# Routed attention on one Trainium2 core: VectorE's maximum of the scores and its selection of the heads' weights change places

## The chip, the cores and the metric

One core of a Trainium2 chip runs the whole program as one launch. The metric is the device time of that launch in microseconds; of the kernel before, three runs gave 4586.84, 4591.37 and 4593.23 us, so the median is 4591.37 us. Engines are named as in the profile: PE is TensorE, DVE is VectorE, ACT is ScalarE, POOL is GpSimd, SP the queue that issues most of the DMAs.

## The reference, cut to what matters

Four stages work on 64 samples of 113 tokens with 256 channels: a state-space mixer, a *routed attention*, a grouped attention and a mixture of experts. The change lies in the routed attention alone:

```
dist = softmax(mean over tokens(x @ Wr + br));  top_vals, top_idx = top_k(dist, 4)   # per sample, of 16 heads
g    = softmax of the sparse distribution, at the 4 chosen heads
Qk, Kk, Vk = (x @ W + b)[chosen heads] * g                                            # 64 channels a head
out  = softmax(Qk @ Kk.T / 8) @ Vk ;  h = h + concat(out) @ Wo + bo
```

So each sample picks 4 of 16 heads, with a gate each, and only these are projected.

## The kernel before, in words

`routed_phase` normalises all samples (lines 936 to 969), chooses heads (`route`, line 979), and then runs `routed_attention` (lines 1056 to 1268), which is the place of the change. It works one sample at a time, in a software pipeline of seven stages: SEL, QKV, SC, EX, TR, O, OUT are 0 to 6 (line 1100). In step i an engine does stage k for sample i - k. `in_steps` (line 773) writes the first 8 steps out, then a hardware loop of 7 rounds with 8 steps each, then the last steps. Each engine works through its own list of stages, strictly in the order of the list, and waits on semaphores of the others.

What DVE does in a step, in the order of before (line 1213):

- `inverse` (L1202), sample i-3: waits for ACT's exponentials of that sample (`a_ex`), then a reciprocal of the row sums, 113x4 (L1205).
- `residual` (L1207), sample i-6: waits for the output projection, adds it to `h` (L1211).
- `select` (L1174), sample i: for each of 4 heads it loads the head's number from SBUF into a register (`value_load`, L1179), multiplies that head's Q, K and V weights by the gate into `wsel`, 128x384 (L1180), and its bias into `bsel` (L1183).
- `highest` (L1195), sample i-2: waits for the scores (`t_sc`), takes the maximum of each row of the 113x452 scores in PSUM (L1197), waits for itself, and writes the negated, scaled maximum `neg` (L1200).
- `biased` (L1188), sample i-1: waits for the Q and K projection, adds the bias into `qk` (L1192).

What PE does in a step (line 1268): output projection of i-6 (L1265), weighted sum of i-5 (L1257), transposition of the weights of i-4 (L1248), scores of i-2 (L1240), projection of i-1 into `pqk` (L1226) and `pv` (L1232). The scores wait for `qk` of their sample (`d_qk`, from `biased`) and, because the score tile `psc` has one buffer, for the exponentials of the sample before (`a_ex`). The projection waits for `select` of its sample.

What ACT does (line 1170): four exponentials of i-3 with their row sums (L1152), which wait for `neg`; the biased output of i-5 (L1166), the copy of the transposed weights of i-4 (L1159), and the copy of V of i-1 (L1144), which waits for PE's `pv`. POOL (line 1137) copies the current input (L1124), multiplies the weights of i-3 by the reciprocal (L1129) and adds the output bias of i-5 (L1135).

SP loads `h` eight samples ahead and stores it back behind `residual`; its lists are not touched.

Of the kernel before, what the change touches and what calls it, by code (L numbers as in the profile page):

```python
# [772 lines left out]
def in_steps(eng, stages, items, lead, unroll=4, base=0):  # L773


    tail = max(lag for lag, _ in stages)

    def step(i, t):
        for lag, work in stages:
            if not isinstance(i, int) or 0 <= i - lag < items:  # L780
                work(i + (base - lag), (t - lag) % unroll)

    for i in range(lead):
        step(i, i % unroll)
    with eng.Fori(0, (items - lead) // unroll) as m:
        for t in range(unroll):
            step(unroll * m + (lead + t), t)
    for i in range(items, items + tail):
        step(i, i % unroll)


def wait(eng, sem, value):

    if not isinstance(value, int) or value > 0:
        eng.wait_ge(sem, value)
# [260 lines left out]
def routed_attention(nc, m, ctx, idf, xnt, wqkv, bcol, wo, bo, picks, heads, h_in, h_out):  # L1056
    A = ACTIVE
    UNROLL = 8
# [40 lines left out]
    N = SAMPLES  # L1099
    SEL, QKV, SC, EX, TR, O, OUT = range(7)  # L1100
    LEAD = 8
# [4 lines left out]
    @block.sync  # L1106
    def _(sp):
        def load(s, t):
            wait(sp, stored[t], 32 * (s // UNROLL) if isinstance(s, int) else (s - t) * 4)
            copy_rows(sp, h[t], h_in[bass.ds(s, 1), :, :].rearrange("s t d -> (s t) d"), loaded[t])  # L1110

        def store(s, t):
            sp.wait_ge(d_h, s + 1)
            copy_rows(sp, h_out[bass.ds(s, 1), :, :].rearrange("s t d -> (s t) d"), h[t], stored[t])

        in_steps(sp, [(OUT + 1, store), (SC, load)], N, LEAD, UNROLL)
        for t in range(UNROLL):
            sp.wait_ge(stored[t], 32 * (N // UNROLL))
# [53 lines left out]
    @block.vector  # L1172
    def _(dve):
        def select(s, t):  # L1174
            wait(dve, t_qkv, (s - 1) * 2)
            wait(dve, a_ot, s - 7)
            for a in range(A):
                rows = slice(DH * (a % 2), DH * (a % 2) + DH)
                head = dve.value_load(heads[0:1, bass.ds(s, 1), a:a + 1].rearrange("p s a -> p (s a)"), min_val=0, max_val=HEADS - 1)  # L1179
                dve.tensor_scalar(wsel[t % 2][:, :, :, a, :],  # L1180
                                  wqkv[:, :, bass.ds(head, 1), :].rearrange("p k h (x d) -> p k (h x) d", x=3),
                                  picks[:, bass.ds(s, 1), a:a + 1].rearrange("p s a -> p (s a)"), None, ALU.mult)
                ins = dve.tensor_scalar(bsel[rows, t, :, a // 2],  # L1183
                                        bcol[rows, bass.ds(head, 1), :].rearrange("p h x -> p (h x)"),
                                        picks[rows, bass.ds(s, 1), a:a + 1].rearrange("p s a -> p (s a)"), None, ALU.mult)
            ins.then_inc(d_sel, 1)

        def biased(s, t):  # L1188
            dve.wait_ge(t_qkv, s * 2 + 1)
            wait(dve, t_sc, s - 1)  # L1190
            bias = bsel[:, t, 0:2, :].rearrange("p x k -> p (x k)")
            dve.tensor_tensor(qk[t % 2][:], pqk[t % 2][:, 0:C].rearrange("p (c t) -> p c t", c=4),  # L1192
                              bias.unsqueeze(2).to_broadcast([P, 4, T]), ALU.add).then_inc(d_qk, 1)

        def highest(s, t):  # L1195
            dve.wait_ge(t_sc, s + 1)
            dve.tensor_reduce(top[0:T, :].rearrange("p (x y) -> p x y", x=2), scored, AX_X, ALU.max).then_inc(d_mx, 1)  # L1197
            dve.wait_ge(d_mx, s + 1)
            wait(dve, a_ex, s - 1)
            dve.tensor_scalar(neg[t % 2][0:T, :], top[0:T, :], -DH ** -0.5, None, ALU.mult).then_inc(d_neg, 1)  # L1200

        def inverse(s, t):  # L1202
            dve.wait_ge(a_ex, s + 1)
            wait(dve, g_pn, s - 1)
            dve.reciprocal(rec[t % 2][0:T, :], tot[t % 2][0:T, :]).then_inc(d_rec, 1)  # L1205

        def residual(s, t):  # L1207
            dve.wait_ge(g_bo, s + 1)
            dve.wait_ge(t_out, s + 1)
            tile = h[t][0:T, :]  # L1210
            dve.tensor_tensor(tile, tile, pout[0:T, 0:D], ALU.add).then_inc(d_h, 1)  # L1211

        in_steps(dve, [(EX, inverse), (OUT, residual), (SEL, select), (SC, highest), (QKV, biased)], N, LEAD, UNROLL)

    @block.tensor
    def _(pe):
# [1018 lines left out]
```

## Time and profile before

| | before |
|---|---|
| median of 3 runs | 4591.37 us (4586.84 to 4593.23) |
| the profiled execution's own time | 4583.86 us |
| its span | 4582.1 us |
| busy: PE / DVE / POOL / ACT | 3674.0 / 2992.7 / 2418.8 / 1973.0 us |
| routed attention, in the trace | about 2213 to 2722 us, 64 samples |
| mean granted TensorE clock | 0.89 |

A share of busy time is an average over four stages with different limits; this change is to be read from the timeline of its own stage. The time that one step takes is read from one reciprocal (L1205) to the next, since DVE issues one in each step. In a row of the timeline the first two numbers are start and duration, and the bracket at its end is the idle time of that engine just before, with what ended it. "issue" there means that the engine waited for nothing that the profile shows, such as its own sequencer with register work, a load of a register or a branch.

### The profile page before, as it was taken

To read this page: it belongs to the slowest core of one execution; us is meant where nothing else is said; L and a number is where in the kernel's file an instruction comes from. 1 tells how busy PE (TensorE), PEld (TensorE's weight loads), DVE (VectorE), ACT (ScalarE), POOL (GpSimd) and SP (SyncE) were. 2 spreads that over 40 slices of the span, in tenths; PEclk is the share of its full clock that TensorE was granted. 3 is DMA by queue.
4 is the path that set the end of the run, shared out by engine and by line. 5 is a ranking of instruction groups with operands and counts; after the bars stand their busy time and mean duration, and the time that the engine had idled before them with its cause. 6 is when DMAs were issued, how large, how long until landed. Compare 5 with 4: busy or idle time off the path is not lost. (4 is left out here: it accounts for less than half of the span.)

```text
span 4582.1 us, 58665 instructions
## 1 busy us (share of the span) xinstructions
PE 3674.0 (80%) x17806; PEld 2248.7 (49%) x17806; DVE 2992.7 (65%) x3876; ACT 1973.0 (43%) x3772; POOL 2418.8 (53%) x1778
## 2 busy tenths in 40 slices
PE   4788878877777888766788865999999995498990
PEld 2344434433333444335666653666666664366660
DVE  2988998989988899895566665666665655200112
ACT  4666666666666666641233331333333342221210
POOL 4777777777777777772222223444444432730225
PEclk8999999989989999996788876999999996599995
DMA  2000000000000000003011022000000002442656
GB/s 68 14 22 22 22 22 19 11 22 22 18 18 22 22 22 13 9 8 97 22 29 31 29 62 57 20 27 23 27 23 27 24 29 62 150 165 94 177 143 147
DMA packets 167141, 211.06 MB, mean 46 GB/s; under 512 B 15472, under 2 KB 151344, under 8 KB 166640
## 3 DMA queue, kind: packets, MB, share of 16 engines
q1 hardware_dynamic: 153424, 171.00, 12.3%
q0 software_dynamic: 12288, 33.57, 3.0%
q10 hardware_dynamic: 1184, 3.58, 0.2%
q8 instruction: 109, 1.79, 0.2%
q14 instruction: 136, 1.11, 0.1%
HBM read 137.52 MB, written 70.58 MB: 45 GB/s over the span
## 5 line engine op out<-in xcount | busy, mean ns | idle before, releaser
L340 POOL TENSOR_TENSOR m_dbu<-m_du,m_bs 128x904 f32<-128x904 f32 x512 | 1080.0, 2120 | 281.7 <-DVE m_hs L552 274.7
L552 DVE TENSOR_TENSOR_SCAN m_hs<-m_da,m_dbu 128x904 f32<-128x904 f32 x512 | 1041.8, 2035 | 78.6 <-ACT m_da L484 62.1
L674 PE MATMUL m_py<-m_hs,idf 128*128 128x452 f32 x2048 | 949.4, 589 | 1.2 <-DVE m_hs L565 1.2
L484 ACT ACTIVATE m_da<-m_delta,m_nega 128x448 f32<-128x448 f32 x1024 | 604.9, 627 | 206.2 <-DVE m_hs L552 195.3
L565 DVE TENSOR_TENSOR m_hs<-m_hs,m_pc 128x904 f32<-128x904 f32 x512 | 560.9, 1095 | 66.7 <-PE m_pc L665 51.8
L674 PEld LDWEIGHTS m_py<-m_hs,idf 128*128 128x128 f32 x2048 | 421.6, 207 | 261.8 <-issue 240.4
L1447 POOL TENSOR_TENSOR ga_pr<-ga_pr,ga_rec 113x1808 f32<-113x1808 f32 x64 | 205.5, 3211 | 558.2 <-DVE ga_rec L1522 558.2
L665 PE MATMUL m_pc<-m_bc,m_sel 96*128 96x452 bf16 x512 | 195.2, 381 | 264.5 <-DVE m_hs L565 264.4
L2100 DVE COPY ex_ans<-ex_pd 128x512 f32<-128x512 f32 x32 | 22.1, 692 | 461.0 <-PE ex_pd L2153 461.0
L1518 DVE TENSOR_REDUCE ga_tot<-ga_pr 113x16 f32<-113x1808 f32 x64 | 130.3, 2036 | 295.3 <-ACT ga_pr L1463 295.3
L1470 ACT ACTIVATE ga_prt<-ga_ptr 113x452 f32<-113x452 f32 x256 | 140.1, 547 | 328.4 <-PE ga_ptr L1600 324.3
L665 PEld LDWEIGHTS m_pc<-m_bc,m_sel 96*128 96x128 bf16 x512 | 50.3, 98 | 437.5 <-DVE m_hs L565 418.3
L473 ACT ACTIVATE m_bs<-m_pp 128x452 f32<-128x452 f32 x256 | 139.6, 545 | 239.9 <-PE m_pp L661 239.9
L1621 PE MATMUL ga_px<-ga_wo,ga_ot 128*113 128x256 f32 x1024 | 236.5, 384 | 0.6 <-ACT ga_ot L1477 0.6
L2142 PE MATMUL ex_pu<-ex_xt,e_wi 128*128 128x512 f32 x512 | 227.5, 603 | 2.3 <-ACT ex_xt L2083 2.3
L2153 PE MATMUL ex_pd<-e_wo,ex_hid 128*128 128x256 f32 x1024 | 225.0, 380 | 1.4 <-ACT ex_hid L2088 1.4
L630 PE MATMUL m_pp<-m_xnt,m_w 128*128 128x452 f32 x512 | 218.1, 548 | 5.8 <-ACT m_upad L405 2.9
L2088 ACT ACTIVATE ex_hid<-ex_pu 128x512 f32<-128x512 f32 x128 | 76.4, 597 | 337.1 <-PE ex_pu L2142 337.1
L1542 PE MATMUL ga_px<-g_xnt,ga_wq 128*128 (+1 forms) x512 | 211.6, 557 | 12.3 <-DVE ga_qm L1494 7.5
L661 PE MATMUL m_pp<-m_bc,m_sel 96*128 96x452 bf16 x256 | 103.7, 405 | 137.1 <-ACT m_bs L473 68.4
L1180 DVE TENSOR_SCALAR ra_wsel<-r_wqkv,r_picks 128x384 f32 x256 | 137.4, 537 | 108.8 <-issue 71.8
L2153 PEld LDWEIGHTS ex_pd<-e_wo,ex_hid 128*128 128x128 f32 x1024 | 193.2, 190 | 30.0 <-ACT ex_hid L2088 3.0
(264 smaller groups left out, 6805.1 us busy)
## 6 DMA issues: line engine op xcount, KB each, us to landing
e_wi<-in_ewi SPq DMA_DIRECT2D x16, 1024.0 KB, 5.1
e_wo<-in_ewo SPq DMA_DIRECT2D x16, 1024.0 KB, 7.7
m_patches<-in_patches SPq DMA_DIRECT2D x16, 768.0 KB, 5.8
places<-ga_zero SPq DMA_DIRECT2D x64, 128.0 KB, 1.7
ex_tok<-places SPq DMA_DIRECT2D x16, 512.0 KB, 8.8
answers<-ex_ans SPq DMA_DIRECT2D x16, 512.0 KB, 9.4
h<-m_fresh SPq DMA_DIRECT2D x16, 448.0 KB
m_h<-h SPq DMA_DIRECT2D x16, 448.0 KB
```

Source lines behind the costliest of these rows:

```text
L340: pool.tensor_tensor(dbu[i % 4][:], du[b][:, 2 * jp:2 * jp + 2].rearrange("p j s t -> p j (s t)"), bs[:, n, :].unsqueeze(1).to_broadcast([ ...
L484: ins = act.activation(da[i % 2][:, j * C:(j + 1) * C].rearrange("p (s t) -> p s t", s=QUAD)[:, :, 1:T], delta[b][:, 2 * jp + j, :, 1:T], ...
L552: dve.tensor_tensor_scan(cell[:].rearrange("p j c -> p (j c)"), da[i % 2][:, 0:2 * C], dbu[i % 4][:].rearrange("p j c -> p (j c)"), 0.0, A ...
L565: dve.tensor_tensor(cell[:], cell[:], pc[:, 0:C].unsqueeze(1).to_broadcast([P, 2, C]), ALU.mult)\
L630: ins = pe.matmul(pp[:, 0:C], weight[:, k, j * P:(j + 1) * P], xnt[:, k, :], start=(k == 0), stop=(k == KD - 1))
L665: pe.matmul(pc[:, 0:C], sel[:, NS + i % NS, :], bc[b][:], start=True, stop=True).then_inc(t_c, 1)
L674: ins = pe.matmul(py[:, j, 0:C], idf[:, :], hs[i % 4][:, j, :], start=(n == 0), stop=(n == NS - 1))
L1447: pool.tensor_tensor(tile, tile, rec[0:T, :].unsqueeze(2).to_broadcast([T, KV * REP, T]), ALU.mult)\
L1542: ins = pe.matmul(px[:, a, 0:C], w[:, k, a, :], xnt[:, k, cols], start=(k == 0), stop=(k == KD - 1))
L1621: ins = pe.matmul(px[0:T, 1, 0:D], ot[t % 2][:, x, r, :], wo[:, x, r, :], start=(x == 0 and r == 0), stop=(x == 1 and r == REP - 1))
L2142: ins = pe.matmul(pu[f % 2][:], wi[b][:, k, f * P:(f + 1) * P], xt[b][:, k, :], start=(k == 0), stop=(k == KD - 1))
L2153: ins = pe.matmul(pd[r][:, g % 2, :], hid[b][:, f, g * P:(g + 1) * P], wo[b][:, f, :], start=(f == 0), stop=(f == FT - 1))
```

## The change

DVE's list of stages in the routed attention gets another order: `highest` stands ahead of `select`. Nothing else is touched; instructions, waits and semaphores are the same ones.

```
-        in_steps(dve, [(EX, inverse), (OUT, residual), (SEL, select), (SC, highest), (QKV, biased)], N, LEAD, UNROLL)
+        in_steps(dve, [(EX, inverse), (OUT, residual), (SC, highest), (SEL, select), (QKV, biased)], N, LEAD, UNROLL)
```

## Rows read from the trace of the kernel before

**Rows 1.** Busy time by stretch: PE, PEld, DVE, ACT, POOL, clock, DMA share, GB/s.

```profile
2213.00:2722.00 509.00, 408.91 (x2816) 339.37 (x2816) 310.17 (x832) 176.84 (x768) 128.16 (x191) 0.87 0.10 30
...
2452.69:2516.13 63.44, 50.46 (x354) 41.87 (x354) 39.05 (x105) 22.09 (x97) 16.00 (x24) 0.88 0.10 30
2435.71:2443.14 7.43, 5.47 (x44) 4.49 (x44) 4.84 (x13) 2.77 (x13) 2.00 (x3) 0.98 0.11 31
```

**Rows 2.** Waits from 2213 to 2722 us: sum, times, longest.

```profile
ACT ra_pr L1152 <- DVE ra_neg L1200: 86.9, 54, 3.3
...
DVE ra_rec L1205 <- ACT ra_pr L1152: 64.6, 61, 2.5
```

**Rows 3.** Timeline of one step, DVE, PE and ACT.

```profile
2435.71 0.18 DVE L1205 RECIPROCAL ra_rec<-ra_tot 113x4 f32<-113x4 f32 x1 [0.90 <-ACT ra_pr L1152]
...
2435.80 0.41 DVE L1211 TENSOR_TENSOR ra_h<-ra_h,ra_pout 113x256 f32<-113x256 f32 x1
2435.82 0.65 PE L1240 MATMUL ra_psc<-ra_qk 64*113 64x113 f32 x8 [0.33 <-ACT ra_pr L1152]
...
2436.86 0.95 DVE L1180 TENSOR_SCALAR ra_wsel<-r_wqkv,r_picks 128x384 f32 x1 [0.65 <-ACT ra_ot L1166]
...
2440.52 0.23 DVE L1183 TENSOR_SCALAR ra_bsel<-r_bcol,r_picks 64x3 f32 x1
...
2440.78 0.63 DVE L1197 TENSOR_REDUCE ra_top<-ra_psc 113x4 f32<-113x452 f32 x1
2441.45 0.17 DVE L1200 TENSOR_SCALAR ra_neg<-ra_top 113x4 f32<-113x4 f32 x1
2441.61 0.63 DVE L1192 TENSOR_TENSOR ra_qk<-ra_pqk,ra_bsel 128x452 f32<-128x452 f32 x1
...
2442.90 0.21 ACT L1152 ACTIVATION_READ_ACCUMULATOR ra_pr<-ra_psc,ra_neg 113x1 f32 x1
...
2443.14 0.18 DVE L1205 RECIPROCAL ra_rec<-ra_tot 113x4 f32<-113x4 f32 x1 [0.90 <-ACT ra_pr L1152]
```

**Rows 4.** Timeline near the stage's end, in a step without a selection.

```profile
2709.56 0.18 DVE L1205 RECIPROCAL ra_rec<-ra_tot 113x4 f32<-113x4 f32 x1 [2.00 <-ACT ra_pr L1152]
...
2709.67 0.65 PE L1240 MATMUL ra_psc<-ra_qk 64*113 64x113 f32 x8
...
2710.37 0.63 DVE L1197 TENSOR_REDUCE ra_top<-ra_psc 113x4 f32<-113x452 f32 x1 [0.31 <-PE ra_psc L1240]
...
2710.72 0.72 POOL L1135 TENSOR_TENSOR ra_h<-ra_h,r_bo 113x256 f32<-113x256 f32 x1
2711.03 0.43 DVE L1200 TENSOR_SCALAR ra_neg<-ra_top 113x4 f32<-113x4 f32 x1
```

**Rows 5.** Timeline of DVE around the end of a round of the loop.

```profile
2444.29 0.94 DVE L1180 TENSOR_SCALAR ra_wsel<-r_wqkv,r_picks 128x384 f32 x1 [0.66 <-ACT ra_ot L1166]
...
2448.46 0.23 DVE L1183 TENSOR_SCALAR ra_bsel<-r_bcol,r_picks 64x3 f32 x1
...
2449.55 0.63 DVE L1192 TENSOR_TENSOR ra_qk<-ra_pqk,ra_bsel 128x452 f32<-128x452 f32 x1
...
2452.69 0.18 DVE L1205 RECIPROCAL ra_rec<-ra_tot 113x4 f32<-113x4 f32 x1 [2.51 <-ACT ra_pr L1152]
...
2453.97 0.81 DVE L1180 TENSOR_SCALAR ra_wsel<-r_wqkv,r_picks 128x384 f32 x1 [0.69 <-issue]
...
2457.74 0.23 DVE L1183 TENSOR_SCALAR ra_bsel<-r_bcol,r_picks 64x3 f32 x1
```

**Rows 6.** Timeline, PE and ACT in the second step of that round.

```profile
2460.56 1.10 PE L1240 MATMUL ra_psc<-ra_qk 64*113 64x113 f32 x8 [3.25 <-ACT ra_pr L1152]
...
2461.60 3.75 PE L1226 MATMUL ra_pqk<-ra_xcur,ra_wsel 128*128 128x113 f32 x16
...
2467.03 0.38 ACT L1144 ACTIVATE ra_v<-ra_pv 113x256 f32<-113x256 f32 x1 [5.69 <-PE ra_pv L1232]
```

**Rows 7.** Timeline of PE in the opening, before the loop.

```profile
2263.48 0.65 PE L1240 MATMUL ra_psc<-ra_qk 64*113 64x113 f32 x8 [1.14 <-ACT ra_pr L1152]
```

## The prediction

> **What bounds the kernel now.** Only the routed attention is touched, so its share is the first thing to read: 509 us of the span of 4582, with PE busy for 409 and DVE for 310 [rows 1]. Neither is full. The list of waits says why: ACT's exponentials wait 86.9 us in 54 steps for DVE's `neg`, and DVE's reciprocal waits 64.6 us in 61 steps for ACT's exponentials [rows 2]. They wait in turn, so one ring runs through both engines. The timeline of a step shows it [rows 3]: reciprocal at 0 (2435.71), residual at 0.09, the first weights at 1.15, the last bias done at 5.04, maximum at 5.07, `neg` from 5.74 to 5.91, then the exponentials until 7.40, while DVE adds the Q and K bias until 6.53 and then idles 0.90, and the next reciprocal at 7.43. The ring is everything that DVE does from reciprocal to `neg`, plus ACT's exponentials. PE's work in this step is 5.47 us [rows 1]. It starts the scores 0.11 after the reciprocal [rows 3], because both were let go by the same exponentials, and is idle for some 2 us at the end.
>
> A round of 8 steps takes 63.44 us [rows 1], not 8 x 7.43 = 59.4. At its last step the branch back costs DVE 2.51 us of idle time [rows 5]; in all seven rounds this lies between 2.46 and 2.68. And after long idle times PE runs at half clock, 1.2 GHz: the scores take 1.10 instead of 0.65, the projection of Q and K 3.75, and the copy of V starts 6.47 us after the scores [rows 6]. The exponentials stand behind that copy on ACT. So the step lasts some 6.47 + 0.38 + 1.49 (four exponentials, from the end of `neg` to 2443.11 in [rows 3]) + 0.11 = 8.45 us from scores to scores.
>
> **The change, part by part.** No instruction is added or removed. What moves is `highest` (0.83 us to the end of `neg`), from behind the selection to ahead of it.
>
> *Removed: the wait for the exponentials.* `neg` is now ready early in the step, and ACT has the selection's time for the exponentials. At full clock they stand behind the copy of V, about 3.6 to 4.0 into the step, and end near 5.5, well ahead of the next reciprocal. DVE's 0.90 of idle time goes: -0.90 a step.
>
> *Added: a wait for the scores.* The scores of a sample need its `qk`, and that is DVE's last work of the step before. Until now they started behind it anyway. Now PE may start only when `biased` ends, and the maximum stands right behind reciprocal and residual. Near the end of the stage there is a step with just this order and no selection [rows 4]: reciprocal at 0, scores 0.11 to 0.76, maximum at 0.81, `neg` at 1.47. I take 0.81. The residual ends at 0.50, so this is a new idle time of 0.31. The handover from DVE's `qk` to PE's scores isn't on the path before; the nearest row is ACT's to PE, from the end of the exponentials at 2443.11 to the next scores 0.14 later. I take this 0.11 behind the reciprocal, with nothing and twice the 0.14 as the bounds. At half clock the scores take 0.45 more, and so does this wait.
>
> *Added: `neg` beside POOL.* POOL's bias add runs then, and `neg` takes 0.43 instead of 0.17 and ends with it [rows 4]. ACT doesn't mind, having the copy of V ahead.
>
> *Moved: the gap ahead of the selection.* The first weights start 1.06 after the start of the residual [rows 3], of which 0.65 is idle: register work and the load of the head's number. The sequencer can't start these before `neg` is issued, because `neg` waits for the maximum. So I put the first weights 1.06 after the start of `neg`: 1.47 + 1.06 = 2.53. The bounds are 1.0 (heads follow each other at 1.02 to 1.13, whatever the engine does) and 1.28, the distance from reciprocal to first weights in [rows 5]. Since `neg` is shorter than the residual, this idle time grows from 0.65 to about 0.8.
>
> *The selection itself.* Its first instruction takes 0.95 beside POOL's work; the others, without it, 0.42. Now it starts when POOL is done. The Trainium skill (SBUF — State Buffer, "Who interferes with whom") says that such a DVE instruction and a GpSimd one hold the shared port pair exclusively, the later one blocked for the whole of the other; rows 3 and 4 agree, with 0.95 and 0.43. By that rule alone each step would win 0.53 here, and the stage 30 us more. I take 0.05: the next head's load sets the distance to the second weights, 1.07 where the port was held and 1.02 to 1.13 where it wasn't. Ends: 0 and 0.53.
>
> *A middle step.* 2.53 + 3.89 (first weights to last bias) + 0.03 + 0.63 (`biased`) = 7.08, and the reciprocal follows at once: -0.35 against 7.43; the steps of 7.57 to 7.80 have the same parts with slower register work inside the selection, which stays. Six of eight steps: -2.1.
>
> *The step with the branch.* Its selection is longer, 4.40 [rows 5]: 2.53 + 4.40 + 0.03 = 6.96 until `biased`, then 3.14 from its start to the reciprocal behind the branch [rows 5] = 10.10, against 9.55: +0.55. The branch's stall had covered the wait for the exponentials, so there was nothing to win, and the longer front has to be paid.
>
> *The first step of a round.* The scores run under the branch's stall, so nothing waits for them: maximum at 0.60, `neg` at 1.37, first weights at 2.48, last bias 4.00 later [rows 5], `biased` done at 7.14, against 7.76: -0.62.
>
> *The clock.* In this first step PE starts about 2.5 before the reciprocal, needs 5.5 and waits for `biased` at 7.14: idle for some 4 us. In three of the seven rounds PE was idle for 3.24 to 3.30 there, and the next step ran at half clock and took 8.35 to 8.41 [rows 6]; in the other four it was idle for 2.1 to 2.5, and the step took 7.56 or 7.57. I take the half clock in all seven: 8.4 instead of the 7.08 or so counted above. That takes back 0.4 x 3 + 1.18 x 4 = 5.9 us.
>
> *The sum.* 7 rounds x (-2.1 + 0.55 - 0.62 = -2.17) = -15.2; half clock +5.9; shorter first weights 0.05 x 56 = -2.8; five steps of the opening at -0.3 = -1.5. Together -13.6, say **-13 us**. The profiled execution (span 4582.1, own time 4583.9) would become 4571. It was 7.5 below the median shown; on the median of 4591.4 that is **4578 us**. DMAs, loads and the stages behind are the same and start that much earlier.
>
> **The rivals.**
>
> *The clock stays up.* Before the loop PE was idle only 1.14 us at most between full-clock steps, and four in a row kept 2.4 GHz [rows 7]; with 2 us and more it fell in every round. The new middle steps leave 1.6. If that is short enough, and even the second step is spared, the loop gives -2.17 x 7 less three times 0.9, with the two small terms -22: 4569. The Trainium skill (TensorE: Matmul & The Clock Gate, "HAM oscillation") holds that idle stretches between bursts make the clock oscillate; that speaks for half-clock steps remaining.
>
> *It all comes back by the clock.* One more full half-clock step in each round, at 7.08 + 1.35: +9.5 against the forecast, 4588, no change to be told. For it: the 4 us hole.
>
> *The copy of V becomes the bound (slower).* Before, exponentials started at `neg`, late, and a half-clock projection was mostly hidden: steps with a projection of 3.4 to 3.7 us still took 7.43 to 7.57. Now they always stand behind the copy of V. If half clock holds in four of the six middle steps, a round costs -2.17 + 4 x 1.32 = +3.1, the loop +22, less 4.3: +17.5, 4609. It decides from 2.1 such steps a round on ((2.17 + 0.61) / 1.32), and a measurement sees it from 3.1. Against it: PE's idle time in a middle step falls, from 2.0 to 1.6.
>
> *The port sets the selection's pace.* The first weights' 0.53 is won in full: 0.48 x 56 = -27 more, 4551. Against it the even distance of the heads.
>
> That the change doesn't take effect is no case: the order of the list is the order of DVE's instructions.
>
> **How the numbers follow.** A measurement here can tell 0.2%, 9.2 us. Forecast 0.50, clock up 0.15, clock takes it back 0.20, copy of V 0.10, port 0.05. Within the forecast the gap ahead of the selection spans -3 to +12 us and the handover -6 to +9, so some of it, about 0.08, falls within 0.2% and a little beyond: faster 0.60, same 0.26, slower 0.14. The range leaves out the port's case and most of the slower one: 4563 to 4600.
>
> **What would show it.** Middle steps of 7.1 us from reciprocal to reciprocal; the maximum 0.8 behind the reciprocal, waiting for the scores by 0.3; `neg` at 0.43 beside POOL and the first weights at 0.42; no wait of the reciprocal for the exponentials at full clock; a last step near 10.1 and a first near 7.1; a half-clock second step of 8.4. I would be wrong by the clock if PE's granted clock in the stage moves far from 0.87 [rows 1], and by the sequencer if the first weights don't start near 2.5.

## The result and the profile after

The changed kernel takes 4559.83 us (median of 4 runs, 4552.6 to 4564.07) beside 4592.3 us for the kernel before (4 runs, 4586.84 to 4595.85): a ratio of 0.9929 [0.9911, 0.9946], some 33 us faster. A second comparison of the same two gives 0.9936 [0.9918, 0.9953], with medians of 4562.01 and 4586.92 us, 25 us apart. The forecast was 4578 us with a range from 4563: the sign was right, the forecast gain of 13 us was less than half of the measured one, and the time fell 3 us under the range.

The profiled execution of the changed kernel took 4564.07 us, its span is 4562.3 us, and the mean granted clock is 0.89, as before. Busy time and clock by stretch, with the columns of [rows 1]: the whole stage, a round of eight steps, and the third step of that round.

```profile
2204.00:2696.46 492.46, 411.53 (x2816) 341.31 (x2816) 287.59 (x832) 171.87 (x768) 128.84 (x193) 0.85 0.11 31
2435.03:2496.41 61.38, 52.27 (x354) 43.57 (x353) 35.94 (x105) 21.49 (x96) 16.12 (x24) 0.83 0.11 31
2449.73:2456.70 6.97, 5.58 (x46) 4.47 (x45) 4.51 (x13) 3.55 (x15) 2.06 (x3) 1.00 0.12 33
```

Beside [rows 1]: the stage is 17 us shorter, the round 63.44 to 61.38. The third step, which took 7.58 before (from its reciprocals), takes 6.97. PE's busy time in the stage is no smaller (411.5 to 408.9): its granted clock went down, from 0.87 to 0.85.

The waits of the stage (sum, times, longest):

```profile
DVE ra_wsel L1180 <- issue: 133.8, 256, 1.5
...
PE ra_psc L1240 <- DVE ra_qk L1192: 69.3, 41, 3.9
DVE ra_top L1197 <- PE ra_psc L1240: 28.3, 58, 1.1
...
DVE ra_rec L1205 <- ACT ra_pr L1152: 11.0, 10, 2.0
...
ACT ra_pr L1152 <- DVE ra_neg L1200: 2.8, 7, 1.0
```

The two waits that made the ring of before, 86.9 and 64.6 us [rows 2], are down to 2.8 and 11.0. Two new ones stand in their place: PE's scores wait for `qk`, and DVE's maximum for the scores. The largest idle time of DVE is now its own register work ahead of the weights.

Timeline of this third step, to be laid beside [rows 3]:

```profile
2449.73 0.18 DVE L1205 RECIPROCAL ra_rec<-ra_tot 113x4 f32<-113x4 f32 x1
2449.82 0.40 DVE L1211 TENSOR_TENSOR ra_h<-ra_h,ra_pout 113x256 f32<-113x256 f32 x1
...
2449.84 0.65 PE L1240 MATMUL ra_psc<-ra_qk 64*113 64x113 f32 x8
...
2450.54 0.63 DVE L1197 TENSOR_REDUCE ra_top<-ra_psc 113x4 f32<-113x452 f32 x1 [0.31 <-PE ra_psc L1240]
2450.89 0.73 POOL L1135 TENSOR_TENSOR ra_h<-ra_h,r_bo 113x256 f32<-113x256 f32 x1
2451.21 0.43 DVE L1200 TENSOR_SCALAR ra_neg<-ra_top 113x4 f32<-113x4 f32 x1
...
2452.27 0.42 DVE L1180 TENSOR_SCALAR ra_wsel<-r_wqkv,r_picks 128x384 f32 x1 [0.63 <-issue]
...
2453.29 0.42 DVE L1180 TENSOR_SCALAR ra_wsel<-r_wqkv,r_picks 128x384 f32 x1 [0.48 <-issue]
2453.37 0.38 ACT L1144 ACTIVATE ra_v<-ra_pv 113x256 f32<-113x256 f32 x1 [2.74 <-PE ra_pv L1232]
...
2454.87 0.22 ACT L1152 ACTIVATION_READ_ACCUMULATOR ra_pr<-ra_psc,ra_neg 113x1 f32 x1
...
2455.89 0.23 DVE L1183 TENSOR_SCALAR ra_bsel<-r_bcol,r_picks 64x3 f32 x1
2456.16 0.63 DVE L1192 TENSOR_TENSOR ra_qk<-ra_pqk,ra_bsel 128x452 f32<-128x452 f32 x1
2456.70 0.17 DVE L1205 RECIPROCAL ra_rec<-ra_tot 113x4 f32<-113x4 f32 x1
```

The exponentials are over at 5.36 behind the first reciprocal, 1.6 us ahead of the next reciprocal. The reciprocal starts 0.54 after the start of the bias add, before its 0.63 has run out: the overlap on one engine of which the forecast took no account.

The end of the round before it, beside [rows 5]:

```profile
2431.97 0.63 DVE L1192 TENSOR_TENSOR ra_qk<-ra_pqk,ra_bsel 128x452 f32<-128x452 f32 x1
...
2435.03 0.18 DVE L1205 RECIPROCAL ra_rec<-ra_tot 113x4 f32<-113x4 f32 x1 [2.43 <-issue]
2435.20 0.42 DVE L1211 TENSOR_TENSOR ra_h<-ra_h,ra_pout 113x256 f32<-113x256 f32 x1
2435.54 0.62 DVE L1197 TENSOR_REDUCE ra_top<-ra_psc 113x4 f32<-113x452 f32 x1
...
2437.49 0.42 DVE L1180 TENSOR_SCALAR ra_wsel<-r_wqkv,r_picks 128x384 f32 x1 [0.55 <-issue]
```

The branch costs 2.43 of idle time, now with nothing to cover, and the maximum in the first step starts at 0.51 without a wait.

Not every round ends so. The loop's seven rounds have six branches back, and the last round runs on into the steps written behind the loop. There the step took 8.41 before, from 2695.66, and takes 7.35 in the changed kernel, from 2670.92. The rows at its end, first the kernel before, then the changed one:

```profile
2704.07 0.18 DVE L1205 RECIPROCAL ra_rec<-ra_tot 113x4 f32<-113x4 f32 x1 [1.52 <-ACT ra_pr L1152]
```

```profile
2678.27 0.17 DVE L1205 RECIPROCAL ra_rec<-ra_tot 113x4 f32<-113x4 f32 x1
```

The clock, in the sixth step of that round, where [rows 6] showed it for the second:

```profile
2471.05 0.17 DVE L1205 RECIPROCAL ra_rec<-ra_tot 113x4 f32<-113x4 f32 x1
...
2471.19 1.11 PE L1240 MATMUL ra_psc<-ra_qk 64*113 64x113 f32 x8 [1.89 <-DVE ra_qk L1192]
...
2472.35 0.63 DVE L1197 TENSOR_REDUCE ra_top<-ra_psc 113x4 f32<-113x452 f32 x1 [0.82 <-PE ra_psc L1240]
...
2477.73 0.38 ACT L1144 ACTIVATE ra_v<-ra_pv 113x256 f32<-113x256 f32 x1 [7.71 <-PE ra_pv L1232]
...
2479.49 0.18 DVE L1205 RECIPROCAL ra_rec<-ra_tot 113x4 f32<-113x4 f32 x1 [0.90 <-ACT ra_pr L1152]
```

The scores take 1.11, so PE runs at 1.2 GHz; V is copied 6.54 after the scores, the exponentials stand behind that copy, and the step lasts 8.44. The forecast had such a step of 8.4 in the second place; here it is the sixth.

### The profile page after: what moved, and what is told of

It reads as the page before. It is cut to its first block and busy times, and to the rows that moved or that the text cites. A ratio compares the mean times of both kernels' runs of the same rounds, so it can differ in the third digit from the quotient of the medians.

```text
span 4562.3 us, 58672 instructions
## 1 busy us (share of the span) xinstructions
PE 3669.9 (80%) x17806; PEld 2248.1 (49%) x17806; DVE 2969.4 (65%) x3876; ACT 1967.6 (43%) x3772; POOL 2419.7 (53%) x1778
## 3 DMA queue, kind: packets, MB, share of 16 engines
q14 instruction: 136, 1.11, 0.1%
## 5 line engine op out<-in xcount | busy, mean ns | idle before, releaser
L1621 PEld LDWEIGHTS ga_px<-ga_wo,ga_ot 128*113 128x113 f32 x1024 | 176.8, 177 | 38.8 <-ACT ga_ot L1477 1.4
```

What stands on the lines that cost most here:

```text
L1621: ins = pe.matmul(px[0:T, 1, 0:D], ot[t % 2][:, x, r, :], wo[:, x, r, :], start=(x == 0 and r == 0), stop=(x == 1 and r == REP - 1))
```

## The experiments

Two words used below: *stage* is the time from the first copy of the current input (L1124) to the first instruction of the grouped attention, and *mixer* the end of the state-space mixer, both read from each run's trace. Ratios are to the kernel before, measured beside each run.

**The spread of the two kernels.** Both were run again unchanged, `null` (the kernel before) and `again` (the changed one) for times and a trace, `null2`, `null3`, `again2` and `again3` for one execution and its trace each.

> The kernel before, unchanged. The change took 17.4 us off the routed attention between the two traces and 19.8 off the profiled executions, but 32 off the medians. Theory A (the rest is scatter between executions): this copy is within 0.1% of before in time, and its trace shows the mixer anywhere between 2093 and 2102 us. Theory B (the stage saves more in most executions than in the two traces): the routed attention of this copy takes clearly more than 509 us.

> The changed kernel, unchanged. Theory A: 17 to 22 us below before, and the mixer ends anywhere between 2093 and 2102 us. Theory C (the new order also speeds up the mixer, by the place of DVE's code or otherwise): 30 us below before again, and the mixer ends near 2093 us, while the copy of before has it near 2102.

> The kernel before once more, for its trace: the stage between 509 and 510 us; the mixer so far ended at 2107.3 and 2107.0. If the mixer's length is scatter between executions, it ends anywhere between 2097 and 2116 here, as in the traces of the other kernels, whose mixer is the same code.

> As null2: stage 509 to 510; by scatter the mixer lies apart from 2107 in at least one of the two, by a tie to the kernel it is 2107 in both.

> The changed kernel once more, for its trace: the stage between 489 and 493 us. Its mixer ended at 2098.7 and 2112.4 so far. If the change shortened the mixer, it ends near 2099 again; if that is scatter, it isn't tied to the kernel.

> As again2: stage 489 to 493; by a tie to the kernel the mixer is near 2099, by scatter anywhere between 2097 and 2116.

| | before: profiled, null, null2, null3 | mean | changed: profiled, again, again2, again3 | mean | difference |
|---|---|---|---|---|---|
| span | 4582.1, 4590.3, 4590.4, 4592.0 | 4588.7 | 4562.3, 4573.7, 4556.7, 4557.5 | 4562.6 | -26.1 |
| stage | 509.8, 509.4, 511.2, 511.9 | 510.6 | 492.5, 489.8, 485.3, 483.0 | 487.7 | -22.9 |
| mixer | 2107.3, 2107.0, 2108.7, 2109.2 | 2108.0 | 2098.7, 2112.4, 2100.4, 2102.7 | 2103.6 | -4.4 |

`null` gave 1.0008 [0.9996, 1.002], `again` the 0.9936 above. So some 23 us are the stage's, and the profiled execution was the slowest of four there. I had expected 489 to 493 for the stage in `again2` and `again3` and 509 to 510 in `null2` and `null3`; all four lie outside. The same sixth step in `again2`:

```profile
2469.81 0.17 DVE L1205 RECIPROCAL ra_rec<-ra_tot 113x4 f32<-113x4 f32 x1
2469.95 0.65 PE L1240 MATMUL ra_psc<-ra_qk 64*113 64x113 f32 x8 [1.89 <-DVE ra_qk L1192]
...
2476.81 0.17 DVE L1205 RECIPROCAL ra_rec<-ra_tot 113x4 f32<-113x4 f32 x1
```

PE was idle for 1.89 here too, and yet the scores ran at 2.4 GHz and the step took 7.00. Of the 64 scores of a run, 13, 13, 12 and 10 took over 0.9 us instead of 0.65 before, and 13, 12, 9 and 7 after. The length of the idle time just ahead alone doesn't decide it. What the clock costs can be read within the changed kernel: of the rounds that end with a branch, those with a second step of 7.7 to 7.8 and a sixth of 8.4 take 61.1 to 61.5, and those with neither 59.0 to 59.6. The sixth step took 8.4 in 6, 5, 2 and 1 of the seven rounds, in the order of the table, where the stage falls from 492.5 to 483.0.

The mixer, whose code is the same, is not explained. It ended within 2107.0 and 2109.2 in the four traces of before, and anywhere from 2098.7 to 2112.4 in the four of the changed kernel; the other kernels end it between 2096.9 and 2116.2, `pad_before` (the order of before, below) at 2100.7. Neither the theory of scatter with its 2093 to 2102 nor the theory that the change shortens it fits all of these.

**Keep PE busy** ahead of the scores, to see what the clock costs. Added to PE's `scores`, with no use made of the results:

```
+            for _ in range(8):
+                pe.transpose(pqk[(t + 1) % 2][0:T, 0:P], idf[:, 0:T], idf[:, :])
             pe.wait_ge(d_qk, s + 1)
```

> The changed order, with 8 transpositions of the identity ahead of PE's wait for qk in each step, written to a PSUM tile that the next projection overwrites. If half clock in steps 2 and 6 of each round (7.8 and 8.43 us against 7.0) is due to PE's idle time of 1.5 to 3.9 us ahead of the scores, the clock stays at 2.4 GHz in most steps and the stage gets 8 to 15 us shorter, since the copy of V is never late. Rival: the half clock costs nothing on the path, or PE's added 1.3 us push the scores back; then no change or up to 20 us longer.

Measured 0.996 [0.9946, 0.9974], 4571.05 us. That is 9 us above the median of `again` (4562.01), but the runs overlap (4558.43 to 4583.23, and 4553.83 to 4575.47). The stage took 483.9 in the one trace, less than the mean of the changed kernel (487.7) and within its spread (483.0 to 492.5). The row is of a stretch that begins 16 us ahead of the stage:

```profile
2205.00:2706.00 501.00, 428.92 (x3370) 360.10 (x3370) 289.35 (x850) 174.00 (x776) 130.23 (x194) 0.95 0.11 30
```

Its clock is 0.95, beside 0.85 to 0.90 in the four traces of the changed kernel. Only 3 of 64 scores were at half clock, and the sixth step took 6.99 or 7.00 in every round. Some of it came back: in four rounds the third step took 7.7 to 8.0, and in one of these the transpositions ran for 1.04 us although `qk` was ready within 0.1, and the maximum waited 1.19 for the scores. The 8 to 15 us that I had expected for the stage are not shown; against the mean it is 4, with what the transpositions took back not parted from it. The mixer ended at 2116.2 in this trace, with its code untouched.

**Leave the bias to POOL out**, in the order of before, for the rival of the port. What is left out is the addition of the output bias to `h` (the stage `out_bias`); the residual waits for the load of `h` instead.

```
-        in_steps(pool, [(SEL, current), (EX, normal), (O, out_bias)], N, LEAD, UNROLL)
+        in_steps(pool, [(SEL, current), (EX, normal)], N, LEAD, UNROLL)
```

> The order of before, without POOL's addition of the output bias (left out of the computation). It runs beside the first weights, which take 0.95 instead of 0.42. If the port is what the selection pays, the first weights take 0.42 to 0.5 and a step falls from 7.43 to 6.9, the stage by 25 us or more. My theory (the sequencer's loads set the distance of the heads): the first weights shrink to 0.45 or so, and the steps stay within 0.15 of what they were, the stage within 8 us of 509.

```profile
2436.82 0.18 DVE L1201 RECIPROCAL ra_rec<-ra_tot 113x4 f32<-113x4 f32 x1 [0.89 <-ACT ra_pr L1148]
...
2437.98 0.42 DVE L1176 TENSOR_SCALAR ra_wsel<-r_wqkv,r_picks 128x384 f32 x1 [0.66 <-ACT ra_ot L1162]
...
2439.20 0.42 DVE L1176 TENSOR_SCALAR ra_wsel<-r_wqkv,r_picks 128x384 f32 x1 [0.67 <-issue]
...
2440.69 0.50 DVE L1176 TENSOR_SCALAR ra_wsel<-r_wqkv,r_picks 128x384 f32 x1 [0.83 <-issue]
```

These rows are of the eighth step of a round. Its first weights took 0.94 before [rows 5] and take 0.42 here, but the second ones start 1.22 later all the same. In every step of the round the distances of the heads are those of before, to 0.03. The steps keep their 7.44 and 7.57, the seventh takes 7.52 instead of 7.43, and the stage took 512.4 in this single execution, beside 509.4 to 511.9. The port's hold cost nothing on the path.

**Load the heads' numbers ahead.** Two kernels put `value_load` into a stage `numbers` behind the residual; `select` then uses the registers. One loads all four numbers there, the other the first alone.

```
+        def numbers(s, t):
+            for a in range(4):      # first_number: range(1)
+                picked[a] = dve.value_load(heads[0:1, bass.ds(s, 1), a:a + 1] ...)
-        in_steps(dve, [(EX, inverse), (OUT, residual), (SC, highest), (SEL, select), (QKV, biased)], ...)
+        in_steps(dve, [(EX, inverse), (OUT, residual), (SEL, numbers), (SC, highest), (SEL, select), (QKV, biased)], ...)
```

> The changed order, with the four heads' numbers loaded into registers behind the residual and ahead of the maximum. My reading is that the 1.06 us from neg to the first weights and the 1.02 to 1.13 between heads are the sequencer's work for those loads, which can now run while the scores are awaited. Then the heads follow each other at 0.65 to 0.7, the selection takes 2.7 instead of 3.9, and a middle step falls from 7.0 to what PE needs, 5.5 to 6.3: at least 40 us less than the changed kernel. Rival: the gaps are the engine's own (a latency of the weights' instruction, or the port); then they stay at 1.02 to 1.13 and nothing is won.

> The changed order, with only the first head's number loaded ahead of the maximum. If the 1.06 us between neg and the first weights is the load of this number, they follow at 0.3 to 0.4, and heads 2 to 4 stay 1.02 to 1.13 apart: a middle step 0.5 to 0.7 shorter unless the load itself holds up the maximum, the stage 20 to 35 us shorter than the changed kernel. Rival (the gap is something else): first weights stay at 1.06 behind neg, no change.

`numbers_first` gave 0.986 [0.9843, 0.9877], 4526.15 us, with a stage of 450.5; `first_number` gave 0.9841 [0.9818, 0.9863], 4516.68 us, with 442.8. Against the changed kernel's 487.7 these are 37 and 45 us less; I had expected at least 40, and 20 to 35. A middle step of `first_number`, which lasts 6.26:

```profile
2435.53 0.17 DVE L1214 RECIPROCAL ra_rec<-ra_tot 113x4 f32<-113x4 f32 x1
...
2436.37 0.63 DVE L1206 TENSOR_REDUCE ra_top<-ra_psc 113x4 f32<-113x452 f32 x1 [0.36 <-PE ra_psc L1249]
2437.03 0.40 DVE L1209 TENSOR_SCALAR ra_neg<-ra_top 113x4 f32<-113x4 f32 x1
2437.36 0.42 DVE L1189 TENSOR_SCALAR ra_wsel<-r_wqkv,r_picks 128x384 f32 x1
...
2438.38 0.42 DVE L1189 TENSOR_SCALAR ra_wsel<-r_wqkv,r_picks 128x384 f32 x1 [0.48 <-issue]
...
2441.79 0.17 DVE L1214 RECIPROCAL ra_rec<-ra_tot 113x4 f32<-113x4 f32 x1
```

The first weights follow `neg` by 0.33 instead of 1.06; that accounts for the 0.71 by which the step is shorter, and the load itself is hidden in the wait for the scores (0.36 here, 0.31 without it). So the step is paced by DVE's register work, with one load ahead of each head. With all four in front the heads are 0.47, 0.66 and 0.47 apart, but the maximum then waits for the loads:

```profile
DVE ra_top L1206 <- issue: 90.8, 40, 2.7
```

So the loads have partly changed place: most steps still took 6.8 to 7.1, where I had expected 5.5 to 6.3. The clock of the stage rose to 0.95 in `first_number`, with 4 of 64 scores at half clock. The Trainium skill (Runtime: NRT & Kernel Launch, "Instruction fetch mechanics") gives some 200 ns for loading one register, for loads from HBM. Carried over to this load from SBUF, as an estimate, it would give 0.2 a step; the measured 0.71, which holds the register work around the load too, decides.

**Put the bias add ahead of the selection**, so that PE's scores can start early.

```
+        in_steps(dve, [(EX, inverse), (OUT, residual), (SC, highest), (QKV, biased), (SEL, select)], ...)
```

> The changed order, with the Q and K bias also ahead of the selection: inverse, residual, highest, biased, select. My theory has the changed kernel's ring go from the end of the bias add (last in DVE's step) through PE's scores to the maximum, so the maximum waits for the scores by 0.3 us at full clock and 0.75 at half clock, 28.3 us in the stage. With the bias add ahead of the selection the scores are ready when the maximum's turn comes: maximum at 0.55 instead of 0.8 behind the reciprocal, the gap ahead of the selection partly covered by the bias add (first weights 1.06 behind its start), a middle step of 6.3 to 6.5 instead of 7.0, the stage 25 to 40 us shorter than the changed kernel. Rival (PE or the copy of V sets the pace): the bias add waits for the projection, a step stays at 7 or gets longer.

Measured 0.9972 [0.9959, 0.9984], 4572.15 us; the stage took 494.1 and a middle step 6.95. I had expected 6.3 to 6.5; the rival held. The last bias is now DVE's last work of the step. PE's projection of that sample waits for it in the code (in the step at 2454 it starts 0.10 behind the last bias, after 1.72 of idle time that the profile calls "issue"), and the bias add waits for the projection:

```profile
PE ra_pqk L1226 <- issue: 86.9, 61, 2.3
DVE ra_qk L1192 <- PE ra_pqk L1226: 72.9, 58, 3.9
```

The order only moves the wait from the maximum to the bias add.

**Both together**, with all four numbers loaded ahead of everything else in the step (`select` uses the registers, as in `numbers_first`):

```
+        in_steps(dve, [(SEL, numbers), (EX, inverse), (OUT, residual), (SC, highest), (QKV, biased), (SEL, select)], ...)
```

> A candidate that may beat both: numbers of the four heads, inverse, residual, highest, biased, select. The loads (3 us of the sequencer) should run while the engine still works on the selection before, whose eight instructions need 2.6 to 2.7 us; the bias add stands ahead of the selection. By my reading DVE then needs 5.6 to 6.0 a step and PE's 5.5 or the ring of scores, projection, copy of V and exponentials (5.85) binds: steps near 6.0, the stage near 410 to 430, that is 60 to 80 us below the changed kernel. Rival: the loads wait for the engine to drain, and it isn't faster than with the numbers loaded behind the residual.

0.9804 [0.9784, 0.9824], 4496.19 us (4492.69 to 4506.17), with a stage of 419.2, within the 410 to 430 expected, and middle steps of 5.85 to 5.87 (the fifth 6.12): it beats both kernels with loads ahead. The loads still take their time, now ahead of the reciprocal, while PE works; the selection is a short burst.

```profile
DVE ra_rec L1214 <- issue: 121.4, 61, 5.1
```

```profile
2423.43 0.18 DVE L1214 RECIPROCAL ra_rec<-ra_tot 113x4 f32<-113x4 f32 x1 [1.98 <-issue]
...
2425.25 0.59 DVE L1189 TENSOR_SCALAR ra_wsel<-r_wqkv,r_picks 128x384 f32 x1
...
2427.02 0.40 DVE L1189 TENSOR_SCALAR ra_wsel<-r_wqkv,r_picks 128x384 f32 x1
...
2429.28 0.18 DVE L1214 RECIPROCAL ra_rec<-ra_tot 113x4 f32<-113x4 f32 x1 [1.62 <-issue]
```

This is the third step of a round. Behind a branch the idle time ahead of the reciprocal is 4.85 to 5.13.

**Move the loop's code**, to see whether its place explains a size that was still open: the second head's weights started mostly 1.19 to 1.24 after the first's in steps 2 to 4 and 8 of a round before, 1.17 in the first and 1.07 in steps 5 to 7, and 1.02 to 1.06 in all eight in the changed kernel. Two longer distances between later heads, 1.38 in step 5 and 1.49 in step 8, stand in both kernels. Both kernels got 128 one-element memsets on DVE ahead of the pipeline; nothing else changed.

```
+        for j in range(128):
+            dve.memset(pad[0:1, j:j + 1], 0.0)
```

> The order of before with 128 one-element memsets on DVE ahead of the loop, some 8 us of their own, to move the place of the loop's code. In before, heads 1 and 2 are 1.21 us apart in steps 2 to 4 of each round and 1.07 in steps 5 to 7, with one long gap in step 5 (1.38) and in step 8 (1.49), the same in every round. By the theory of the code's place, the long gaps and the change from 1.21 to 1.07 move to other steps, and the steps of 7.57 with them; by the theory of the neighbours (POOL, PE, the clock) all stay in the steps where they are. If the mixer's length hangs on the code that follows, it leaves 2107 to 2109 too.

> The changed order with the same 128 memsets. The heads are 1.02 to 1.03, 1.13 and 1.03 apart here. By the theory that the moved maximum freed the first two heads (they no longer start beside POOL), 1.02 stays wherever the code lies; by the theory of the code's place it becomes 1.07 to 1.21 in some steps. The difference to pad_before in the stage should again be 17 to 29 us in either case, more in executions with few half-clock steps.

1.0009 [1.0, 1.0019] and 0.9954 [0.9937, 0.997]; the stages, with the memsets, took 515.1 and 488.6, 26.5 apart. The gaps of 1.21 and 1.38 stayed in the same steps in `pad_before`, and `pad_after` had 1.02 to 1.05 between the first two heads. My theory, the place of the code, falls as far as a shift by 128 instructions can tell; no other shift was tried.

## Why the prediction was wrong in size and right in kind

The waits and the path were those of the forecast. What failed is the sum, by four of its terms:

- the bias add at the end of a step, put at its full 0.63, where the reciprocal follows 0.54 behind its start: 0.09 in each of 56 steps, some 5 us (an estimate from these rows);
- "shorter first weights", put at 0.05 a step and 2.8 us: the distance from the first to the second weights fell by 0.95 us a round in the means of four traces each, 6.7 us in seven rounds;
- the step with the branch, put at +0.55 in seven rounds: it lost 0.2 in six, and the seventh has no branch back and gained 0.4 to 1.1;
- the half clock, put into the second step of every round: it was there in part, and in the sixth step instead.

A round, step by step, each from one reciprocal to the next; the forecast is [rows 1]'s round with the prediction's terms, without the 0.05 for the first weights:

| step | 1 | 2 | 3 | 4 | 5 | 6 | 7 | 8 | sum |
|---|---|---|---|---|---|---|---|---|---|
| before | 7.76 | 8.35 | 7.58 | 7.57 | 7.80 | 7.44 | 7.43 | 9.51 | 63.44 |
| forecast | 7.14 | 8.40 | 7.23 | 7.22 | 7.45 | 7.09 | 7.08 | 10.10 | 61.7 |
| changed, profiled | 6.90 | 7.80 | 6.97 | 7.03 | 7.32 | 8.44 | 7.12 | 9.80 | 61.38 |
| changed, `again2` | 6.91 | 7.15 | 6.99 | 6.99 | 7.35 | 7.00 | 7.00 | 9.63 | 59.02 |

The row of `again2` is its fastest round that ends with a branch. The whole stage, in us, the forecast with the 0.05 for the first weights, the measured differences from the means of four traces each (each row rounded by itself):

| part of the stage | forecast | measured |
|---|---|---|
| opening, up to the loop | -1.5 | -2.4 |
| first steps of six rounds | -4.0 | -4.9 |
| second steps of six rounds, with the half clock | +2.3 | -2.1 |
| third to seventh steps of six rounds | -12.0 | -10.7 |
| eighth steps of six rounds, with the branch | +3.0 | +1.2 |
| last round, and the steps behind the loop | -1.4 | -4.2 |
| sum | -13.6 | -22.9 |

- **The ring, its two new waits and the gap ahead of the selection: right.** Maximum at 0.81 behind the reciprocal, waiting 0.31 for the scores; `neg` 0.43 beside POOL, as the Trainium skill's rule on the port has it (SBUF — State Buffer, "Who interferes with whom"); first weights at 2.54 (forecast 2.53) and 0.42 long; no wait for the exponentials at full clock.
- **Six middle steps at -0.35: too little.** The forecast was 2.53 + 3.89 + 0.03 + 0.63 = 7.08; the third step above has 2.54 + 3.85 + 0.04 + 0.54 = 6.97. Most of the miss is the 0.54: I let the bias add run out before the reciprocal. At full clock the steps of 7.43 lost the 0.43 of this (`again2`, 7.00); in the profiled execution the seventh, behind a half-clock step, lost 0.31.
- **"Slower register work inside the selection, which stays": false in part.** The third, fourth and fifth steps, 7.57 to 7.80 before, lost 0.45 to 0.61 in these two executions, since in the third and fourth the gap of 1.21 between the first and second head became 1.02. The 1.38 in the fifth did stay. The removal of POOL's add did not shorten the 1.21, nor did a move of the code, so its cause stays open.
- **Last step +0.55: too much.** From the start of the bias add to the reciprocal behind the branch it is 3.06 instead of 3.14, behind a front that is shorter by the terms above; the step takes 9.6 to 9.9 and not 10.10. The loss is +0.2 in the mean of the six rounds that end with a branch. The prediction says of the branch's idle time "in all seven rounds", but the trace has it six times. The seventh round's last step took 7.78 to 8.41 before and 7.34 or 7.35 after, and it was charged with +0.55 too.
- **First step -0.62: too little,** -0.86. The maximum needs no wait and starts at 0.51 rather than 0.60, and `biased` has the same shorter end.
- **The clock: kind right, place and constancy wrong.** PE was idle for 3.87 us ahead of the second step, as forecast, and the step had scores of 1.11, but the clock came back within it and it took 7.80. The half clock came in the sixth step instead (8.44), which the forecast had not. That is how the profiled execution arrives at 61.38, near the 61.7 by errors that cancel. In `again2` and `again3` seven of the twelve rounds that end with a branch escape both, or nearly, at 59.0 to 59.5; the others take 60.3 to 61.4. Summed over the first seven steps of all rounds, what they took above their full-clock length was 3.1 us before and 9.5 after in the means of four traces each (an estimate, with the usual full-clock step as the base): +6.4, beside the forecast +5.9. So the size of this term was right by luck, and the 9 us by which the forecast for the stage was short are not the clock's.
- **The rivals of the clock: neither as written.** With the clock up (4569) there would be no half-clock scores in the loop, and there were up to 12. With one more half-clock step in each round (4588) a step like the sixth would have come on top of a second of 8.4. It came beside a second of 7.7 to 7.8, and the two rounds of the four traces with a second of 8.4 had no such sixth. The measured 4560 lies as near to 4569 as to the port rival's 4551, so the time alone does not part the rivals.
- **The port rival: out,** by `no_pool_bias`. **The copy of V as the bound** shows in single steps (the sixth, 8.44), in which the reciprocal waits for the exponentials; that is at most one such step a round, where it would have decided from 2.1 on.
- **Outside the stage.** The means of the spans differ by 26.1, of which the stage is 22.9. The mixer is 4.4 shorter in the mean, where the forecast put nothing, and the rest of the kernel 1.2 longer; no run ties either to the change.

## What to carry to other kernels

When two engines wait for each other in turn, move the short instruction that the other engine needs ahead of the long work of its own: here 0.83 us of maximum moved ahead of 4 us of selection won 0.43 to 0.61 in a middle step at full clock, with the new wait of 0.31 for the scores counted in. Then look at idle times marked "issue" ahead of every instruction of a group: here they were register work, and moving one register load into a wait that exists anyway won more (45 us of the stage) than the reordering did (23). Add up distances from start to start and not durations, count how often the loop really branches back, and sum such a forecast over several executions, since the same step can take 7.00 or 8.43 by the clock alone.

## What the runs showed that was not expected

- A load of a head's number and the register work with it stand between `neg` and the first weights for 1.06 us from start to start, and 0.33 are left when that number is loaded ahead. In the loop most heads stay 1.02 to 1.14 apart as long as each has its load (1.38 and 1.49 once each in a round), and come some 0.47 and 0.66 apart in `numbers_first`.
- The branch at a round's end leaves DVE idle for 2.16 to 2.46 us in the changed kernel and for 2.44 to 2.75 before. It comes six times for seven rounds.
- A longer DVE instruction beside POOL (0.95 for 0.42) cost nothing in time: the next head's weights start at the same distance either way.
- PE ran the same sixth step, after the same 1.89 us of idle time, at 1.2 GHz in one execution and at 2.4 GHz in another.
